# Preparation stage of a graph-network kernel: edge lists loaded as 96 rows plus remainders, four turned blocks to a copy, and the power of the variance in two pieces

### What is the reference?

```python
xn = (x - mean) / sqrt(var + 1e-5)                      # layernorm of every row
deg = segment_sum(1, dst_with_loops, N)                  # N = 6250
dinv = rsqrt(deg)
H = xn @ W_gnn
gnn = segment_sum(H[src] * dinv[src] * dinv[dst], dst, N) + b   # then leaky relu
mix = linear_attention(xn, qkv_weight) @ proj_weight.T + b      # relu(q), relu(k), 16 heads
x = x + gnn + mix
out = x + top2_of_8_experts(layernorm(x))
```

### What does the change do?

- Each edge list is loaded with three transfers instead of two: rows 0 to 95 (`EBULK` = 96), row 96, and the remainder. `dst` is loaded before `src`. The loads of `x` wait for `src`, the list that is now last.
- `dst` is cast and turned first. Four blocks are turned into one PSUM tile and copied into columns with one instruction: 2 copies a list instead of 8.
- The columns of `src` and the bounds of the windows are taken after the first two batches of one-hots instead of before them all.
- VectorE's share of the statistics is taken after 28 batches instead of after 46, and the power of its 14 columns of the variance is an instruction of its own; that of the other 35 columns follows ScalarE's sums.
- ScalarE sums one part of `x` ahead of the weights (`BEFORE` 2 to 1), and TensorE counts 8 batches ahead of them instead of 14 (`ALONE` 7 to 4).

```diff
+EBULK = EFULL // 16 * 16
-BEFORE = 2
+BEFORE = 1
 FIRST = 8
-ALONE = 7
+ALONE = 4
+STATS_AT = 14
...
@@ sync
-                    for rows, col, loaded in zip(edge_rows, (src, dst), edges_loaded):
-                        full = EFULL * ROWT * P
-                        sp.dma_start(rows[0:EFULL, :], col[0:full].rearrange("(r e) -> r e", e=ROWT * P)
-                                     ).then_inc(loaded, 16)
+                    row_len = ROWT * P
+                    for rows, col, loaded in ((edge_rows[1], dst, edges_loaded[1]), (edge_rows[0], src, edges_loaded[0])):
+                        for first, end in ((0, EBULK), (EBULK, EFULL)):
+                            sp.dma_start(rows[first:end, :],
+                                         col[first * row_len:end * row_len].rearrange("(r e) -> r e", e=row_len)
+                                         ).then_inc(loaded, 16)
                         sp.dma_start(rows[EFULL:EFULL + 1, 0:EREST],
-                                     col[full:E].rearrange("(r e) -> r e", r=1)).then_inc(loaded, 16)
+                                     col[EFULL * row_len:E].rearrange("(r e) -> r e", r=1)).then_inc(loaded, 16)
...
@@ gpsimd
-                    pool.wait_ge(var_set, 2)
-                    pool.tensor_tensor(rstd[:, :], var_eps[:, :], minus_half[:, :], ALU.pow).then_inc(roots_set, 1)
+                    for n, these in enumerate((slice(ACT_PARTS * NT // XPARTS, NT), slice(0, ACT_PARTS * NT // XPARTS))):
+                        pool.wait_ge(var_set, n + 1)
+                        pool.tensor_tensor(rstd[:, these], var_eps[:, these], minus_half[:, these], ALU.pow
+                                           ).then_inc(roots_set, 1)
...
@@ tensor
-                    n = 0
-                    for k in (0, 1):
-                        pe.wait_ge(edge_step, k + 1)
-                        for b in range(ROWT):
-                            pe.wait_ge(edges_copied, n + 1)
-                            pe.transpose(turned[n % 2][:, 0:ER], edge_rows_f[k][0:ER, b * P:(b + 1) * P],
-                                         ident[0:ER, 0:ER]).then_inc(edges_turned, 1)
-                            n += 1
-                    pe.wait_ge(edges_copied, n + 2)
+                    for n, k in enumerate((1, 0)):
+                        pe.wait_ge(edge_step, n + 1)
+                        for half in (0, 1):
+                            pe.wait_ge(edges_copied, 2 * n + half + 1)
+                            for b in range(4):
+                                cols = slice((half * 4 + b) * P, (half * 4 + b + 1) * P)
+                                last = pe.transpose(turned[half][:, b * ER:(b + 1) * ER], edge_rows_f[k][0:ER, cols],
+                                                    ident[0:ER, 0:ER])
+                            last.then_inc(edges_turned, 1)
...
                     some_node_tiles(pe, count, 0, ALONE)
+                    pe.wait_ge(edges_copied, 6)
...
@@ scalar
-                    act.wait_ge(edges_loaded[1], 32)
+                    act.wait_ge(edges_loaded[0], 48)
...
@@ vector
-                    for k in (0, 1):
-                        dve.wait_ge(edges_loaded[k], 32)
+                    for k in (1, 0):
+                        dve.wait_ge(edges_loaded[k], 48)
                         step(dve.tensor_copy(edge_rows_f[k][0:ER, :], edge_rows[k][0:ER, :]))
...
-                    for k in (0, 1):
-                        col = (src_col, dst_col)[k]
-                        for b in range(ROWT):
-                            dve.wait_ge(edges_turned, n + 1)
-                            dve.tensor_copy(col[:, b:ET:ROWT], turned[n % 2][:, 0:ER]).then_inc(edges_copied, 1)
-                            n += 1
+                    def columns(col, n):
+                        for half in (0, 1):
+                            dve.wait_ge(edges_turned, 2 * n + half + 1)
+                            dve.tensor_copy(col[:, :].rearrange("p (r b) -> p b r", b=ROWT)[:, half * 4:half * 4 + 4, :],
+                                            turned[half][:, 0:4 * ER].rearrange("p (b r) -> p b r", b=4)
+                                            ).then_inc(edges_copied, 1)
...
+                    columns(dst_col, 0)
...
-                    some_node_tiles(dve, one_hots, 0, EARLY)
+                    some_node_tiles(dve, one_hots, 0, 1)
+                    columns(src_col, 1)
+                    window_bounds()
+                    some_node_tiles(dve, one_hots, 1, STATS_AT)
...
                     dve.tensor_tensor(var_eps[:, others], square_mean[:, :], gap_square[:, :], ALU.add).then_inc(var_set, 1)
+                    some_node_tiles(dve, one_hots, STATS_AT, EARLY)
                     dve.wait_ge(squares_summed, ACT_PARTS * per)
```

More of the change, by code:

```diff
@@ L1174, in _ @@
                                          ).then_inc(w_loaded[b], 16)
-                    sp.wait_ge(edge_step, 8)
+                    sp.wait_ge(edge_step, 12)
                     for side in (0, 1):
@@ L1338, in after_steps @@
                         dve.wait_ge(edge_step, steps)
-                    for k in (0, 1):
-                        dve.wait_ge(edges_loaded[k], 32)
+                    for k in (1, 0):
+                        dve.wait_ge(edges_loaded[k], 48)
                         step(dve.tensor_copy(edge_rows_f[k][0:ER, :], edge_rows[k][0:ER, :]))
-                    after_steps()
-                    dst_groups = edge_rows_f[1][0:ER, :].rearrange("r (g e) -> r g e", g=2)
-                    step(dve.tensor_reduce(w_ends[0:ER, 0, :], dst_groups, AX_X, ALU.min))
@@ L1347, in _ @@
[L1347 to L1355, removed]
@@ L1356, in _ @@
-                    assert steps == 8
-                    n = 0
-                    for k in (0, 1):
-                        col = (src_col, dst_col)[k]
-                        for b in range(ROWT):
-                            dve.wait_ge(edges_turned, n + 1)
-                            dve.tensor_copy(col[:, b:ET:ROWT], turned[n % 2][:, 0:ER]).then_inc(edges_copied, 1)
-                            n += 1
-                    dve.wait_ge(edges_copied, n + 2)
+                    def columns(col, n):
[4 more added lines that the diff above has]
+                                            ).then_inc(edges_copied, 1)
@@ new lines, in window_bounds @@
+                    def window_bounds():
+                        dst_groups = edge_rows_f[1][0:ER, :].rearrange("r (g e) -> r g e", g=2)
+                        step(dve.tensor_reduce(w_ends[0:ER, 0, :], dst_groups, AX_X, ALU.min))
+                        step(dve.tensor_reduce(w_ends[0:ER, 1, :], dst_groups, AX_X, ALU.max))
+                        after_steps()
+                        step(dve.tensor_copy(w_ends_i[0:ER], w_ends[0:ER]))
+                        after_steps()
+                        step(dve.tensor_single_scalar(w_tile_i[0:ER], w_ends_i[0:ER], 7, ALU.arith_shift_right))
+                        after_steps()
+                        step(dve.tensor_scalar(w_clamped[0:ER, 0, :], w_tile_i[0:ER, 0, :], NT - 1, None, ALU.min))
+                        step(dve.tensor_scalar(w_clamped[0:ER, 1, :], w_tile_i[0:ER, 1, :], NT - 1, 1,
+                                               ALU.min, ALU.add))
+                        assert steps == 12
@@ L1365, in _ @@
+                    columns(dst_col, 0)
+                    dve.wait_ge(edges_copied, 4)
                     step(dve.tensor_copy(dst_i[:, :], dst_col[:, :]))
@@ L1427, in _ @@
                     dve.tensor_scalar(degree[:, :], ps_deg[:, 0:NT], 1.0, None, ALU.add).then_inc(degree_set, 1)
-                    dve.wait_ge(roots_set, 1)
+                    dve.wait_ge(roots_set, 2)
                     moment(dve.tensor_tensor(rstd[:, NT - 1:NT], rstd[:, NT - 1:NT], real_row[:, :], ALU.mult))
@@ L1450, in low_part @@
                                           parts[b][:, 0:tiles, 0, :], ALU.subtract).then_inc(lo_part_set, 1)
-                    scales(slice(0, FIRST), 2)
+                    scales(slice(0, FIRST), 3)
                     scaled_rows(0, 2, 0)
@@ L1458, in _ @@
                         low_part(u, 2, u)
-                    scales(slice(FIRST, NT), 3)
+                    scales(slice(FIRST, NT), 4)
                     turns_of_4 = (NT // 2 - 1 - alone) // 4
```

### What did one profiled run look like?

The page is one execution under the profiler, slowest core; times in us unless marked ns, Lnnn a source line. Parts: engine busy times, 40 slices in busy tenths (PEclk is TensorE's granted clock), DMA queues, the critical chain, the costliest instruction groups (busy, mean ns, idle before and its releaser), DMA issues. The chain is left out here.

```text
span 2200.0 us, 41890 instructions
## 1 busy us (share of the span) xinstructions
PE 1805.4 (82%) x9801; PEld 1313.9 (60%) x9802; DVE 1289.0 (59%) x2921; ACT 556.2 (25%) x1147; POOL 1271.6 (58%) x1249
## 2 busy tenths in 40 slices
PE   1870788898989999999999799999979058989996
PEld 1860455555655555655665477777756047878885
DVE  2889344444544555555555599999945234555553
ACT  0554111111111111111111122222246024545553
POOL 1311677777777777777777255555537734444443
PEclk9999999999999999999999899999999569999999
DMA  3405777777777777777777333333255747788776
GB/s 139 166 0 214 231 238 234 235 232 238 233 234 233 235 230 232 238 232 234 232 236 220 119 105 110 114 109 106 100 214 205 284 120 150 163 160 167 161 149 123
DMA packets 165833, 405.52 MB, mean 184 GB/s; under 512 B 22827, under 2 KB 26924, under 8 KB 165806
## 3 DMA queue, kind: packets, MB, share of 16 engines
q0 software_dynamic: 86240, 259.79, 43.6%
q1 hardware_dynamic: 66146, 119.79, 16.1%
q10 hardware_dynamic: 13420, 25.65, 3.1%
HBM read 300.80 MB, written 104.34 MB: 184 GB/s over the span
## 5 line engine op out<-in xcount | busy, mean ns | idle before, releaser
L1514 POOL DMA_INDIRECT gathered<-gather_table,src_now x784 | 749.8, 956 | 288.6 <-issue 276.1
L1548 PE MATMUL ps_sum<-gathered,one_hot 128*128 128x512 f16 x1952 | 458.6, 382 | 78.6 <-DMA gathered<-gather_table,src_now 37.1
L1634 DVE TENSOR_SCALAR one_hot<-iota,tile_start,dst_col 128x128 bf16 x976 | 247.2, 336 | 242.3 <-issue 242.3
L1548 PEld LDWEIGHTS ps_sum<-gathered,one_hot 128*128 x1952 | 175.9, 98 | 322.7 <-issue 140.3
L1622 DVE TENSOR_TENSOR acc<-acc,ps_sum x245 | 168.3, 687 | 240.0 <-PE ps_sum L1548 238.2
L866 POOL DMA_INDIRECT out<-y,row_tokens x108 | 169.6, 1570 | 195.5 <-DVE y L1033 161.5
L142 PE MATMUL ps_qv<-w_qkv_thi,xn_tlo 128*128 128x512 f32 x392 | 172.3, 439 | 0.0
L247 POOL TENSOR_TENSOR acc<-proj_t,g 128x512 f32 (+1 forms) x49 | 63.6, 1299 | 170.2 <-DVE g L365 170.2
L142 PE MATMUL ps_qv<-w_qkv_thi,xn_thi 128*128 128x512 f32 x392 | 155.2, 396 | 0.0
L142 PE MATMUL ps_qv<-w_qkv_tlo,xn_thi 128*128 128x512 f32 x392 | 155.0, 395 | 0.0
L132 PE MATMUL ps_x_e<-ident,rows 128*128 128x128 f32 x432 | 61.3, 287 | 99.7 <-DMA rows<-sorted_rows 99.5
(11 more groups left out here) (314 smaller groups left out, 4094.0 us busy)
## 6 DMA issues: line engine op xcount, KB each, us to landing
rows<-sorted_rows SPq DMA_DIRECT2D x55, 516.0 KB, 4.8
gathered<-gather_table,src_now POOLq DMA_INDIRECT x784, 3.7
q_rows<-q ACTq DMA_DIRECT2D x49, 256.0 KB, 3.8
proj_rows<-q_rows SPq DMA_DIRECT2D x49, 256.0 KB, 2.7
out<-acc SPq DMA_DIRECT2D x49, 256.0 KB, 2.0
x_rows_b<-in_x SPq DMA_DIRECT2D x48, 256.0 KB
proj_t<-in_x SPq DMA_DIRECT2D x48, 256.0 KB, 2.9
acc<-in_x ACTq DMA_DIRECT2D x6, 1792.0 KB, 17.2
```

The lines of the kernel that those rows point to most:

```text
L1514: pool.indirect_dma_start(ring[:, g, e, :, :].rearrange("p a d -> p (a d)"), None, table, bass.IndirectOffsetOnAxis(src_now[b][:, g * GE + ...
L1548: last = pe.matmul(ps_sum[:, half, :], one_hot[:, half, e, :], ring[:, g, e, part, :], start=e == 0 and part == 0, stop=e == GE - 1 and pa ...
L1634: last = dve.tensor_scalar(one_hot[:, half, e, :], iota[:, :], start, dst_col[:, bass.ds(at * GE + e, 1)], ALU.add, ALU.is_equal)
```

### How fast was the old version?

| | before |
|---|---|
| median of 3 runs | 2197.17 us (2196.79 to 2198.69) |
| the profiled execution's own time | 2201.71 us |
| its span in the trace | 2200.0 us |
| busy PE / DVE / ACT / POOL over the span | 82% / 59% / 25% / 58% |
| mean granted TensorE clock | 0.967 |
| stretch 0 to 180 us: busy PE / DVE / ACT / POOL | 97.9 / 124.9 / 69.1 / 41.8 us |

### What did the forecast say?

It took the preparation as a chain on VectorE, waiting for slowly loaded edge lists until 36.4 us. Terms of -36 + 4.5 + 3 - 2 = -30.5 us gave 2166 us, range 2156 to 2176 us.

### Did it help?

Faster: a run takes 1.3% less time than it did.

| | before | after |
|---|---|---|
| median | 2197.93 us (2196.79 to 2200.34, 4 runs) | 2168.93 us (2166.32 to 2172.41, 4 runs) |
| the profiled execution's own time | 2201.71 us | 2169.07 us |
| its span in the trace | 2200.0 us | 2167.4 us |
| busy DVE in the first 180 us | 124.9 us | 152.7 us |
| mean granted TensorE clock | 0.967 | 0.967 |

The ratio is 0.9866, 95% interval 0.9852 to 0.988: 29.0 us less, 1.3%. The forecast was 2166 us. Single executions of one kernel lay up to 10 us apart (2193.08 to 2203.18 for the kernel before).

The account below looks back on a forecast made before the run.

Parts of the forecast that it names:

- A load of 97 rows is not spread over the DMA engines: Edge-list loads: 97 rows, a prime, crawl at 25 to 27 GB/s because not spread over the DMA engines; 96 divide by 16.
- The arrival of the lists: Start of the preparation: at some 380 GB/s a 388 KB list takes 1 us, dst there at about 6 us, src at 7.
- The one-hots begin 36 us earlier: VectorE's chain in the preparation: the one-hots begin at about 13.5 us instead of 49.7 us, 36 us earlier.
- Displaced work comes back: VectorE between batches of one-hots: window bounds (2.9 us) and src copies (1.5 us) come back, +4.5 us.
- The wait at the weights: TensorE, 8 batches ahead, waits for ScalarE near 40 us, and weight loads meet those of x: +3 us.
- The power in two pieces: End of the statistics: about 6.5 of the power's 9.1 us hide behind the last three batches, -2 us.
- The sum: Whole preparation: -36 + 4.5 + 3 - 2 = -30.5 us, and nothing after the preparation changes.
- The strongest way to no gain: Edge-list loads: 96 rows still run at 25 GB/s, TensorE held up from about 40 to 70 us, about 2196 us.

### Why was the prediction right?

**Main cause.** The gain of 29.0 us (2197.93 to 2168.93) is the loading of the two edge lists. As transfers of 97 rows they ran at some 26 GB/s, one after the other, and VectorE could cast the last one only at 36.36 us; with 96 rows and one row apart it does so at 8.84 us, and all that hangs on it moves forward. With only that split added to the kernel before, it took 2171.06 against 2199.42 us, 28.4 us less. With all the rest of the change but not the split it took 2198.02 us, no difference (ratio 0.9997, 0.9986 to 1.0007). So the split is practically the whole result as the change stands.

**A load of 97 rows is not spread over the DMA engines.** This step held. Before, each list of 388 KB ran at 25 to 27 GB/s; with 96 rows the stretch ran at up to 272 GB/s; with 89 rows and 8 rows apart it ran at 24 to 27 GB/s again and the kernel took 2193.96 us. So it is neither the remainder nor a number of rows just too large: 97 and 89 are primes, 96 is 6 times 16. No run tried a number that is neither a prime nor a multiple of 16, so the runs alone don't say which of the two matters. The window from 8 to 20 us of the kernel before shows 26 GB/s with a busy share of 0.06 over the 16 DMA engines, which is one engine at work; the kernel after has a share of 0.98 from 4.5 to 6 us:

```profile
8.00:20.00 12.00, 0.00 (x0) 0.00 (x0) 0.00 (x0) 0.00 (x0) 0.00 (x0) 1.00 0.06 26
4.50:6.00 1.50, 0.00 (x0) 0.00 (x0) 0.00 (x0) 0.00 (x0) 1.43 (x3) 1.00 0.98 272
```

(columns: window, its length, busy time and instructions of PE, PEld, DVE, ACT, POOL, then TensorE clock, DMA share, GB/s.) The Trainium skill states the rule on the page "DMA: Bandwidth & Descriptors", section "Why a DMA increments its semaphore by 16 and not by 1": a transfer uses the largest number of engines up to 16 that divides, on both sides, the size of the slowest dimension that is larger than one. By it 97 and 89 rows get one engine and 96 rows get 16, and the traces agree with their busy shares of 0.06 for 97 rows and for 89 and 0.98 for 96.

**The arrival of the lists: dst at 6 us, src at 7 us.** Half right. VectorE's casts began at 6.33 and 8.84 us. The rate of 380 GB/s, taken from the loads of x, was too high for this short stretch; the slices from 3 to 9 us show 93 to 272 GB/s, with 351 GB/s only between 4.5 and 5.2 us, and they also hold 0.5 MB of weight rows beside the 0.8 MB of the lists. Whether the weight rows delayed src wasn't tested. TensorE turned dst while VectorE waited for src, so src's delay of 1.8 us came to only 0.5 us at the first one-hot, forecast at 13.5, measured at 13.97 us.

**The one-hots begin 36 us earlier.** Measured 35.8 us (49.74 to 13.97).

**Displaced work comes back: +4.5 us.** Measured 4.6 us, from 17.21 to 21.84 us.

**The wait at the weights: +3 us.** The mechanism was half right and the term too small. VectorE's longest wait grew from 3.1 to 7.5 us, +4.4. It is TensorE behind ScalarE, which issued seven loads of x for 22.9 us and the eighth for 2.9 us, began its sums at 35.1 us (forecast at about 33) and ended the first part at 45.1 us. The second reason given, weight loads that meet the loads of x, played no part: TensorE's 6.61 us there ended with ScalarE's copy, and its waits show none for a weight load. With 14 batches ahead of the weights in place of 8 the wait fell to 0.7 us and the kernel took 2161.01 us, 7.9 us less than the whole change, with the scales 6.7 us earlier. That is more than the 4.4 us by which the wait had grown, since with 14 batches even the 3.1 us of the kernel before are gone. So the forecast priced at 3 us a wait that came from one number of the change and not from its order of work.

**The power in two pieces: -2 us.** Measured -1.8: from the degree to the first scale it was 3.7 us before and 2.0 after (137.42 to 139.38). In the kernel before:

```profile
...
164.59 0.21 DVE L1427 TENSOR_SCALAR degree<-ps_deg 128x49 f32<-128x49 f32 x1 [1.89 <-PE ps_deg L1267]
...
```

and the first scale began at 168.31 us. The power of 35 columns took 6.96 us (forecast 6.5) and ended just before the degree was there.

**The sum.** -35.8 + 4.6 + 4.4 - 1.8 = -28.6 us against a forecast of -30.5; the trace has -28.9 at the start of the scales. The misses of the terms add up to 1.9 of the 2.9 us between 2166 and 2168.93; the last 1 us is within what the runs of one kernel differ by. Nothing behind the preparation was to change, and up to the next stage's first gather nothing did: it started 28.9 us earlier (225.46 to 196.54), as the scales did. The two profiled spans lie 32.6 us apart; the other 3.7 us arise behind that gather, where the code is the same, and the medians, 29.0 us apart, don't have them.

**The strongest way to no gain** was that 96 rows would still crawl. For the crawl itself it gave about 2196 us, and with the split undone 2198.02 us were measured; but its picture of TensorE held up from 40 to 70 us was wrong. As x also waits for the lists, ScalarE and VectorE moved together and the wait stayed at 7.5 us.

**The two halves of the change.** Beside the kernel with the split alone, the new order and the wide copies bring the first one-hot 8.5 us forward (22.47 to 13.97), and 4.6 us of displaced work and a 4.4 us longer wait take nearly all of it back. With the power's 1.8 us this nets 1.3 us by this sum, 1.8 us by the start of the scales (141.16 to 139.38). It is the cut from 14 batches to 8 that makes it so little: with 14 kept, the scales begin at 132.67 us, 8.5 us before those of the split alone, and the time is 2161.01 against 2171.06 us. What the order of the lists, the wide copies, the later statistics and the shorter first sums bring one by one, no run shows.

### What carries over to other kernels?

When a load shows a steady rate near one sixteenth of what its neighbours reach, look at the number of rows before anything else: cutting 97 rows into 96 and 1 was worth 28 us, the reordering around it 2 us as it was made and 10 us with one number left as it had been. After an early stage is moved forward, line up again where two engines meet: a count of batches that was chosen for one timing can be wrong in the new one. Here 8 batches ahead left VectorE standing for 7.5 us, and the old 14 brought that down to 0.7. Work that is started earlier but gets other work put in its way gains only the difference.

### What did the runs show of the hardware?

- While the lists sat on one DMA engine, their issuer was held up too. Before, SyncE spent 14.44 us issuing the 2.6 KB remainder of dst behind the 97 rows (7.12 us to 21.56 us on its queue), and the first weight rows behind it took 15.0 us to land; after, the same issue took 0.22 us and the same rows landed in 4.0 us. With all of the change but the split, and src as the second list, the remainder of src took the same 14.44 us.
- One copy of 392 columns from PSUM in place of four of 98 is by itself a small gain: VectorE was busy for 1.57 us with the two wide copies of dst and for 2.0 us with the eight narrow ones. More came from the chain: eight narrow copies, each behind a turn, spanned some 3 us (40.03 to 43.09 us for src), while the eight turns of dst end at 8.68 us, before its wide copies begin at 9.45.
- The power -1/2 on GpSimd costs by the column: 2.62 us for 14, 6.96 for 35, 9.13 for 49, about 0.19 us each.
